# A recommender tower on one core: ten tables looked up by matmul instead of six, four samples' Gram matrices per matmul with the diagonal blocks copied out and regrouped by DMA, loop unrolled

### What is the reference?

```python
B, F, D = (2048, 26, 128)
e = jnp.stack([tbl_0[ids[:, 0]], ..., tbl_25[ids[:, 25]]], axis=1)
sd = jnp.einsum('bfd,bd->bf', sparse_values, dense_features)
ss = jnp.einsum('bfd,bgd->bfg', sparse_values, sparse_values)
iu, ju = jnp.triu_indices(F, k=1)
z = jnp.concatenate([dense_features, sd, ss[:, iu, ju]], axis=1)
h = jnp.concatenate([z, r_dense_features], axis=1)       # 607 columns
h = jnp.maximum(h @ W_top1 + b_top1, 0.0)                # 512
h = jnp.maximum(h @ W_top2 + b_top2, 0.0)                # 256
y = h @ W_top3                                           # 1
```

### What was edited?

Four more of the 1000-row tables (features 14, 16, 18 and 21) are looked up by one-hot matmul, so ten are looked up and sixteen gathered. The one-hot work is done two tables at a time (512 columns an operation), in units of two chunks, in a ring of three units, and all the look-ups of a tile stand ahead of its transposes. The tables are loaded in turn through three staging places. In `vectors` the four samples of one matmul lie in four column groups of 32, and samples in pairs of neighbours; a matmul moves 4 x 27 columns. Each of the four diagonal 32x27 blocks of a batch of four matmuls is copied in one piece into `grams` (ScalarE two, VectorE two), with four PSUM banks for the products. Once a tile's sixteen batches are there, 36 DMAs gather the needed rows into three chunks of 128 rows in `pairs`, so layer 1 has three chunks of pair rows instead of six. The layers of a tile run in the next one: layer 1 after the first half of its Gram products, layer 2 after the second half's transposes. All engines' loops are unrolled.

```diff
-LOOKED_UP = [2, 4, 6, 7, 8, 10]
+LOOKED_UP = [2, 4, 6, 7, 8, 10, 14, 16, 18, 21]
-RING = 2
+RING = 3
+COLUMNS = 32
+CGROUPS = P // COLUMNS
+RUN = TILE // CGROUPS
+BANKS = 4
+BQ = 4
+BATCHES = RUN // BQ
+KC = 3
+ROWS = [2, 5, 8, 11, 14, 18, 20, 24, 26]
...
-        vectors = sb("vectors", [P, TILE, SLOT], F32)
+        vectors = sb("vectors", [P, RUN // 2, CGROUPS * COLUMNS, 2], F32)
...
+        def regroup(queue, t, cgroups):
+            for c in cgroups:
+                for n, r in enumerate(ROWS):
+                    queue.dma_start(pairs[FIRST[n]:FIRST[n] + r, :, c * RUN:(c + 1) * RUN],
+                                    grams[c * COLUMNS:c * COLUMNS + r, KC * n:KC * n + KC, :]
+                                    ).then_inc(regrouped, 16)
...
         @block.sync
+            for t in range(tiles):
+                if t > 0:
+                    grams_ready(sp, t - 1)
+                    regroup(sp, t - 1, range(CGROUPS))
+                    if t + 1 < tiles:
+                        load_x(t + 1)
+                    store(t - 1)
...
         @block.tensor
+                for q in range(BQ):
+                    s = k * BQ + q
+                    last = nc.tensor.matmul(ps_g[k % BANKS][:, q, :], vectors[:, s // 2, :, s % 2],
+                                            slots[:, :, s // 2, 0:VECTORS, s % 2], start=True, stop=True)
...
+            for t in range(tiles):
+                for pair in range(LB):
+                    if t == 0:
+                        pe.wait_ge(lo_made, 2 * pair + 2)
+                    look_up(t, pair)
+                turn(t, 0)
+                for k in range(BATCHES // SUBS):
+                    multiply(t, k)
+                if t > 0:
+                    layer1(t - 1)
+                turn(t, 1)
+                if t > 0:
+                    layer2(t - 1)
+                for k in range(BATCHES // SUBS, BATCHES):
+                    multiply(t, k)
+                    if t > 0 and k == BATCHES * 3 // 4 - 1:
+                        layer3(t - 1)
+            layer1(tiles - 1)
+            layer2(tiles - 1)
+            layer3(tiles - 1)
...
         @block.scalar
+            def gram_out(t, k):
+                act.wait_ge(products, t * BATCHES + k + 1)
+                if t > 0:
+                    act.wait_ge(regrouped, t * MOVES * 16)
+                for c in range(0, CGROUPS, 2):
+                    frm, to = gram_places(k, c)
+                    last = nc.scalar.copy(to, frm)
+                last.then_inc(act_grams, 1)
...
+            def round_pairs(t):
+                act.wait_ge(regrouped, (t + 1) * MOVES * 16)
+                nc.scalar.copy(pairs_hi[:], pairs).then_inc(pairs_hi_out, 1)
...
         @block.vector
+                for c in range(UC):
+                    chunk = n * UC + c
+                    last = nc.vector.tensor_scalar(onehot[:, unit % RING, c, :, :], spread[:, 2 * pair:2 * pair + 2, :],
+                                                   rown_sb[:, chunk:chunk + 1], None, ALU.is_equal)
```

More of the change, by code:

```diff
@@ L41, with unit_of, block_of, turned_block @@
 CHUNKS = 8
-HALVES = 2
-HC = CHUNKS // HALVES
-RING = 2
-LB = -(-NL // 2)
+UNITS = 4
+UC = CHUNKS // UNITS
+RING = 3
+LB = NL // 2
 GB = -(-NG // 4)
 BLOCKS = LB + SUBS * GB
[L55 to L102, removed]
+KC = 3
+ROWS = [2, 5, 8, 11, 14, 18, 20, 24, 26]
+FIRST = [sum(ROWS[:n]) for n in range(len(ROWS))]
+MOVES = CGROUPS * len(ROWS)
+STAGES = 3
+STAGE = CHUNKS * P
+STEPS = M1 + M2 + 1
 def gathers(g):
     return range(4 * g, min(4 * g + 4, NG))
-STEPS = M1 + M2 + 1
+def unit_of(t, pair, n):
+    return (t * LB + pair) * UNITS + n
+def block_of(t, b):
+    return t * BLOCKS + b
+def turned_block(t, u, g):
+    return block_of(t, LB + u * GB + g)
+def uses_before(bank, block):
+    return (block - bank + 1) // 2
+def by_scalar(t, b):
+    return b < LB or block_of(t, b) % 2 == 0
 def build_dlrm_tower(nc, ids, looked_ids, dense, tables, small_tables, w1_pairs, w1_dense, b1, w2, b2, w3, eye,
@@ L174, in build_dlrm_tower @@
[L174 to L177, removed]
+        sizes = [VECTORS * RUN, KC * TILE, 2 * TILE, TILE]
+        work = sb("work", [P, sum(sizes)], F32)
@@ L218, in build_dlrm_tower, with item_wd, item_w2, step_of @@
         stored = sem("stored")
-        y_sent = sem("y_sent")
+        def item_wd():
+            return NL
+        def item_w2():
+            return NL + 1
+        ITEMS = NL + 3
+        def step_of(t, step):
+            return t * STEPS + step
+        def regroup(queue, t, cgroups):
[4 more added lines that the diff above has]
+                                    ).then_inc(regrouped, 16)
+        def grams_ready(queue, t):
+            queue.wait_ge(act_grams, BATCHES * (t + 1))
+            queue.wait_ge(dve_grams, BATCHES * (t + 1))
+            if t > 0:
+                queue.wait_ge(pairs_hi_out, t)
+                queue.wait_ge(pairs_split, t)
         block = ctx.enter_context(nc.Block())
@@ L236, in load_dense @@
[L236 to L246, removed]
@@ L248, in _, with load_ids @@
-            sp.sem_inc(y_sent, FREE)
-            load_idx(0, 0, 0)
-            load_spread(0, 0)
+            by_place = ids.rearrange("(t c u q) f -> c u q t f", t=tiles, c=CGROUPS, u=SUBS)
+            def load_ids(first, end, into):
+                for c in range(CGROUPS):
+                    for u in range(SUBS):
+                        to = idx[c * COLUMNS:(c + 1) * COLUMNS, first * SUBS + u:(end - 1) * SUBS + u + 1:SUBS, :]
+                        sp.dma_start(to, by_place[c, u, :, first:end]).then_inc(into, 16)
@@ L278, in _ @@
[L278 to L285, removed]
-            load_next(0, 2, 1)
-            with sp.Fori(0, tiles - 3) as t:
-                load_next(t, 3, 0)
-                load_next_spread(t, 3)
-                load_next_dense(t, 3)
-                store(t, 1)
-                load_next(t, 3, 1)
@@ L293, in _ @@
-            store(0, tiles - 2)
-            store(0, tiles - 1)
+                if l >= STAGES:
+                    sp.wait_ge(lo_made, l - STAGES + 1)
+                sp.dma_start(staged[l % STAGES].rearrange("p (c d) -> p c d", c=CHUNKS), small_tables[:, l]
+                             ).then_inc(staged_in[l % STAGES], 16)
+                if l == 2:
+                    load_ids(1, tiles, ids_in)
+            load_x(0)
+            load_x(1)
+            n = item_wd()
+            sp.wait_ge(lo_made, n - STAGES + 1)
@@ L296, in _ @@
+            for t in range(tiles):
[5 more added lines that the diff above has]
+                    store(t - 1)
+            grams_ready(sp, tiles - 1)
+            regroup(sp, tiles - 1, range(0, CGROUPS // 2))
+            store(tiles - 1)
+            sp.wait_ge(stored, 16 * tiles)
         @block.gpsimd
         def _(pool):
-            with pool.Fori(0, tiles) as t:
-                for u in range(SUBS):
-                    pool.wait_ge(idx_in[u], t * 16 + 16)
-                    pool.wait_ge(rows_used[u], t + FREE)
-                    pool.sem_inc(gathering, 1)
-                    for n, f in enumerate(GATHERED):
-                        nc.gpsimd.indirect_dma_start(
-                            rows[u][:, n, :], None, tables[f],
-                            bass.IndirectOffsetOnAxis(ap=idx[u][:, f:f + 1], axis=0),
-                        ).then_inc(rows_in[u][n // 4], 16)
+            for n in range(tiles * SUBS):
+                t, u = divmod(n, SUBS)
+                if n == 0:
+                    pool.wait_ge(first_ids_in, 16 * CGROUPS * SUBS)
+                if n == SUBS:
+                    pool.wait_ge(ids_in, 16 * CGROUPS * SUBS)
+                if t > 0:
+                    for bank in range(2):
+                        pool.wait_ge(turned[bank], uses_before(bank, turned_block(t - 1, u, GB)))
+                for v, f in enumerate(GATHERED):
+                    nc.gpsimd.indirect_dma_start(
+                        rows[u][:, v, :], None, tables[f],
+                        bass.IndirectOffsetOnAxis(ap=idx[:, n, f:f + 1], axis=0),
+                    ).then_inc(rows_in[u][v // 4], 16)
@@ L332, in turn, with bank_free, look_up @@
-            def turn(t, some):
-                for u, g in some:
-                    b = gathered_block(u, g)
-                    each = 16 * len(gathers(g))
-                    pe.wait_ge(rows_in[u][g], t * each + each)
-                    bank_free(t, b)
+            def bank_free(number):
+                if number >= 2:
+                    pe.wait_ge(vectors_out[number % 2], number // 2)
+            def look_up(t, pair):
+                number = block_of(t, pair)
+                bank_free(number)
+                for n in range(UNITS):
+                    unit = unit_of(t, pair, n)
+                    pe.wait_ge(onehot_made, unit + 1)
+                    for c in range(UC):
+                        for h in range(2):
+                            l, chunk = 2 * pair + h, n * UC + c
```

(211 more changed lines are left out.)

545 lines of the change are left out of this document (165 added, 380 removed).

### What does the profiler show before the change?

How to read it: one execution, slowest core, us unless ns; L and a number is a source line. 1 busy time by engine, 2 the same in 40 slices (tenths; PEclk the granted TensorE clock), 3 DMA queues, 4 the chain that set the end, 5 groups by cost and what they waited for, 6 DMA issues and landing times.

```text
span 513.8 us, 9569 instructions
## 1 busy us (share of the span) xinstructions
PE 403.2 (78%) x2992; PEld 385.1 (75%) x2992; DVE 300.2 (58%) x888; ACT 342.8 (67%) x1142; POOL 319.8 (62%) x324
## 2 busy tenths in 40 slices
PE   0464867997589978897899967897779967897767
PEld 0463757996589968896899957896779957896766
DVE  0793755953766636855557536765557546765451
ACT  0363599359972799448992799548992699548942
POOL 5757877777776477737776477747877477730000
PEclk9987688998989968998689979999799979999779
DMA  4955221252223412242122611252112321210000
GB/s 69 364 214 113 52 53 51 54 113 64 50 52 59 89 47 52 51 83 66 47 57 56 92 47 47 51 75 80 44 52 59 94 52 51 51 31 0 0 1 1
DMA packets 22395, 34.54 MB, mean 67 GB/s; under 512 B 8424, under 2 KB 16240, under 8 KB 22256
## 3 DMA queue, kind: packets, MB, share of 16 engines
q0 software_dynamic: 10240, 20.99, 15.6%
q1 hardware_dynamic: 11712, 13.40, 12.2%
q10 hardware_dynamic: 432, 0.00, 0.0%
HBM read 34.37 MB, written 0.01 MB: 67 GB/s over the span
## 4 chain that ended last, share of the span: by engine, by line
PE 43%; ACT 36%; issue 9%; DMA 4%; DVE 4%; POOL 3%; SPq 1%; ACTq 0%; DVEq 0%
ACT work L533 26%; PE ps_h L373 7%; PE ps_g L359 7%; PE ps_h L377 7%; PE ps_h L374 7%; ACT work L539 6%; PE ps_v L340 5%; PE ps_v L325 5%; PE ps_v L326 5%; DMA vectors<-in_small_tables 3%; POOL rows L305 3%; ACT vectors L520 2%; DVE work L674 2%; DMA rows<-in_tbl,idx 2%; ACT pairs_hi L548 1%
## 5 line engine op out<-in xcount | busy, mean ns | idle before, releaser
L305 POOL DMA_INDIRECT rows<-in_tbl,idx x320 | 319.6, 999 | 135.5 <-issue 101.9
L533 ACT COPY work<-ps_g 32x48 f32<-32x48 f32 x752 | 176.7, 235 | 20.7 <-PE ps_g L359 8.5
L359 PE MATMUL ps_g<-vectors 128*128 128x104 f32 x1024 | 153.7, 315 | 35.5 <-ACT work L539 24.4
L359 PEld LDWEIGHTS ps_g<-vectors 128*128 128x128 f32 x1024 | 145.8, 228 | 45.3 <-ACT work L539 30.4
L645 DVE TENSOR_SCALAR onehot<-spread,rown_sb 128x256 fp32r<-128x256 int32 x384 | 118.3, 375 | 14.6 <-DMA rown_sb<-in_row_numbers 14.4
L325 PE MATMUL ps_v<-onehot,table_hi 128*128 128x256 f32 x384 | 99.1, 295 | 23.6 <-DVE table_lo L735 18.4
L674 DVE COPY work<-ps_g 32x48 f32<-32x48 f32 x272 | 66.5, 244 | 67.5 <-PE ps_g L359 63.5
L326 PE MATMUL ps_v<-onehot,table_lo 128*128 128x256 f32 x384 | 97.4, 290 | 0.0
L325 PEld LDWEIGHTS ps_v<-onehot,table_hi 128*128 128x128 f32 x384 | 76.7, 200 | 24.8 <-DVE table_lo L735 18.4
L520 ACT COPY vectors<-ps_v 128x512 f32<-128x512 f32 x56 | 62.0, 1107 | 31.0 <-PE ps_v L326 24.7
L326 PEld LDWEIGHTS ps_v<-onehot,table_lo 128*128 128x128 f32 x384 | 76.8, 200 | 0.0
(11 more groups left out here) (46 smaller groups left out, 294.7 us busy)
## 6 DMA issues: line engine op xcount, KB each, us to landing
spread<-in_looked_ids SPq DMA_DIRECT2D x8, 768.0 KB
rows<-in_tbl,idx POOLq DMA_INDIRECT x320, 2.5
vectors<-in_small_tables SPq DMA_DIRECT2D x4, 512.0 KB, 11.8
work<-in_w_pairs SPq DMA_DIRECT2D x1, 1536.0 KB, 16.5
rows<-in_small_tables SPq DMA_DIRECT2D x2, 512.0 KB, 13.0
x<-in_dense SPq DMA_DIRECT2D x8, 128.0 KB
wd_raw<-in_w_dense SPq DMA_DIRECT2D x1, 512.0 KB, 10.7
w_raw<-in_w SPq DMA_DIRECT2D x1, 512.0 KB, 11.9
```

The source lines that it names most:

```text
L305: nc.gpsimd.indirect_dma_start(rows[u][:, n, :], None, tables[f], bass.IndirectOffsetOnAxis(ap=idx[u][:, f:f + 1], axis=0),).then_inc(rows ...
L359: last = nc.tensor.matmul(ps_g[k % 2][:, q, 0:QUAD * MOVING], vectors[:, s:s + QUAD, :].rearrange("p s v -> p (s v)"), vectors[:, s:s + QU ...
L533: last = nc.scalar.copy(*share(u, k, s, g))
```

### How fast was the old version?

| | before |
|---|---|
| median of three runs | 516.13 us |
| span of the profiled execution | 513.8 us |
| TensorE matmul busy | 403.2 us (78%) |
| ScalarE busy | 342.8 us (67%) |
| GpSimd busy | 319.8 us (62%) |
| VectorE busy | 300.2 us (58%) |
| indirect gathers (L305) | 320, mean 999 ns |
| chain that ended last | PE 43%, ACT 36%, issue 9% |

### Faster or slower?

The kernel now needs 22.6% more time.

The kernel after takes 632.52 us (median of four runs, 630.14 to 634.1) beside 516.17 us for the kernel before on the same chip: ratio 1.226, 95% interval 1.223 to 1.230. It is slower by 116 us, and the time lies far above the range.

The account below looks back on a forecast made before the run. The prediction took ScalarE's copies to bound the Gram stage before and TensorE after, VectorE the look-ups; stages summed to 56.2 us a tile, saving near 2 us on each of seven tiles, with start and end about even: 500 us, range 474 to 527.

Parts of the forecast that it names:

- The prediction's sum of a tile: Steady loop, one tile: look-ups 23, transposes 4.7 and 3.2, Gram 16.6, layers 8.7, together 56.2 us against 58.1 before.
- the rivals: Strongest way to lose: 36 regrouping transfers at 1 us delay next Gram copies some 5 us; about 537 us; slower: 0.21.
- the stages before it: Ahead of a tile's Gram stage: look-ups about 23 us, set by VectorE, and the first transpose half 4.7 us.
- start and end: Outside the loop: ten tables through three staging places lengthen the start, shorter layer 1 shortens the end; about even.
- ScalarE's Gram copies set the Gram stage: Kernel before: a Gram batch takes ScalarE about 3.4 us, TensorE 2.03 us; ScalarE sets the stage, roughly 28 us a tile.
- the 108-element copies: Gram stage: 32 copies replace 94 on ScalarE a tile, 0.3 to 0.35 us each; stage falls to TensorE's 16.6 us.
- The look-up stage: Start of each tile: seventeen one-hot units of two 512-wide operations, each twice 0.308 us; about 23 us, set by VectorE.
- Block copies: Copies that gate the transposes, done in two halves: 1.1 us each, making the halves cost 4.7 and 3.2 us.

### Why was the prediction wrong?

**The main cause.** The change ends each tile's Gram products with 36 small on-chip transfers on the sync engine's queue. They are issued one behind the other: 0.83 us each even when nothing is in their way, 38.1 us in all in a tile beside which the next tile's row numbers are loaded, and the last has landed 41.5 us after the first was started. The next tile's Gram copies may not start before, but TensorE reaches that stage some 22 us after the last tile's end. It fills four spare banks and then stands for 18.2 us. With 32 of the 36 transfers left out the kernel takes 513.4 us, not 632.5: 119 us less, beside a loss of 116 us. Of these, 104 us are in the loop and 13 us at the end.

**Bytes or number.** It is the number of transfers. With one row in each, a fourteenth of the pieces, the kernel still takes 604.0 us (a single run) and a transfer 0.68 us where nothing else is loaded, so the bytes are worth some 28 us. With half of them on ScalarE's queue and every byte moved, it takes 547.4 us.

The Trainium skill, "DMA: Bandwidth & Descriptors", section "Issuing engines are not separate DMA queues", says that starting DMAs from several engines only saves the sequencer's time to start them, which is usually small beside the DMA. The runs agree that this time is what a second queue saves; but here it is not small: 0.83 us for a transfer that has landed 2.0 us after its start, and 29.8 us for 36 in a row. The Trainium skill, "DMA: Bandwidth & Descriptors", section "Rules for kernel authors", advises joining small transfers into large ones, since below 64 KB one mostly pays overhead. These have 1.5 to 19.5 KB, and the 0.68 us of a one-row transfer against 0.83 us agrees.

**The step that failed.** The prediction's sum of a tile (look-ups, transposes, Gram, layers, 56.2 us, and 500 us for the kernel) had no term for the regrouping at all. It stood only among the rivals, at 1 us a transfer, with some 5 us of wait a tile and 537 us. The 1 us came out (38.1 / 36 = 1.06 us), but by luck: it is a mean of 29 transfers at 0.7 to 0.9 us and seven at 1.1 to 2.8 us beside the reload of the row numbers, and the prediction had no such slowing. The wait was mis-sized: 36 such transfers and their landing end 41.5 us after the tile, TensorE comes to the Gram stage after 22 us and its four banks last 4 us more, so 16 us of wait follow, and 18.2 us were measured with the copies that come after. The prediction had priced the stages before it at 28 us (23 of look-ups and 4.7 of transposes), by engine times that came out shorter, and left the landing out. A shorter look-up stage made the wait longer, since the transfers ran beside it. A second step failed with it: start and end were called about even, and are 35.9 us longer together, of the 117.4 us by which the profiled executions differ; the loop has the other 81.5 us.

**What the wait cost besides.** The granted clock was 1.00 (2.4 GHz) in the 4.00 us of Gram matmuls ahead of the wait. It averaged 0.60 over the 18.1 us in which TensorE stood and 0.59 over the 7.3 us behind, between its two levels of 1.2 and 2.4 GHz. The sixteen Gram matmuls behind the wait took 6.69 us, where sixteen took 4.00 us ahead of it.

**A second wait, hidden behind the first.** The reload of the row numbers, from which the next tile's one-hot columns are made, is 1.28 MB instead of 0.77 MB. It is issued only when a tile's look-ups are done, and takes about 20 us to land. VectorE meets it in program order ahead of the layer-1 splits that TensorE needs. In the changed kernel almost nothing shows (1.7 us behind the start), since the regrouping is later still; with 32 of the 36 transfers left out, VectorE waits 6 to 8 us a tile for the reload. That is why leaving them out gave 513.4 us and not the 480 to 495 us expected; with the reload left out as well, the kernel takes 476.1 us. The reload also slows the transfers: without it they take 29.8 us, not 38.1, and the kernel with all 36 of them takes 567.0 us (a single run).

**What was right.** The prediction said that ScalarE's Gram copies set the Gram stage of the kernel before. A stretch of that stage there agrees: ScalarE is busy for 14.0 of 15.0 us, TensorE for 10.1 (window and length, busy time of TensorE's matmuls and weight loads, VectorE, ScalarE and GpSimd, granted clock, DMA share, GB/s).

```profile
303.00:318.00 15.00, 10.11 (x68) 9.55 (x68) 9.54 (x38) 14.03 (x59) 11.95 (x11) 0.80 0.17 45
```

The change does take this away: where nothing makes it wait, a batch of four matmuls goes at TensorE's pace (eight in 7.8 us), and the 108-element copies are cheaper than forecast, 0.238 and 0.269 us where 0.3 to 0.35 were estimated. The look-up stage was put at 23 us for 34 one-hot operations of 512 columns; at the 0.616 us that the prediction took for one, they add up to 20.9 us, and they measure 15.8 us, 0.465 us each. So it is not VectorE that sets this stage, as the prediction had it: in the kernel after, TensorE's look-up matmuls fill all of its 19.0 us, and VectorE is busy for 16.1 of them:

```profile
249.80:268.80 19.00, 19.00 (x166) 19.00 (x165) 16.12 (x37) 3.07 (x7) 9.43 (x9) 1.00 0.20 47
```

Block copies take 0.61 us, not 1.1. With 32 of the 36 transfers and the reload left out, a tile takes 49.9 us, not the 56.2 forecast and not the 58.4 of before, and the kernel 476.1 us, 7.5% under the kernel before. The granted clock is part of it: 1.00 over the loop of that run, 0.92 over the loop of the kernel before. So the engines' side of the forecast erred on the slow side, and the transfers took more than all of it.

**The start and the end.** The loop starts 22 us later than before: the first one-hots run at 26.0 us, not 14.4, behind the larger row numbers; ten tables pass through three staging places; and ScalarE waits 9 us for the layer-1 weights, which are loaded only when the tables have left their staging places. These are readings of the trace; no run changed the start by itself, and 20 to 22 us of it stay in every variant. The end is 13.6 us longer, by the last tile's regrouping: 18 transfers on each of two queues, 17 us with the landing. With four transfers a tile instead of 36 it is as short as before (20.3 against 19.8 us).

**Whether the change can pay.** With everything still computed, half of the transfers on ScalarE's queue and the reload in five pieces, the kernel takes 520.9 us, 1.2% slower than before (0.9 to 1.4%). Most of the loss is undone, but the issue time then falls on ScalarE, and the trace shows TensorE waiting up to 2.4 us for a late block copy of ScalarE's. Fewer, larger regrouping transfers were not tried, so whether they would bring it under the kernel before stays open.

### What carries over to other kernels?

Count DMA issues on a queue as work of an engine: number times the issue time read from a trace, plus one landing, and set it against the time until the first reader comes; a faster engine stage brings that reader earlier. When a transfer replaces many small copies, its row belongs in the sum of the tile, not among the risks. Where two transfers hide one behind the other, leaving out one shows only the difference to the next: leave out both to see what the engines need.

### What did the runs show of the hardware?

An on-chip transfer of 2 to 26 partition rows with three pieces of 256 bytes a row held the queue that issues it for 0.7 to 0.85 us; 36 of them took 29.8 us, and 36 of one row each 24.5 us. The nine loads of layer-1 weights from memory by the same queue, with the same numbers of rows, took 3.20 us, 0.36 us each; what makes the difference was not tried. Beside a 1.28 MB broadcast load on the other queue, single issues grew to 1.1 to 2.8 us, and those of one row to 1.3 to 1.9 us. Two queues issued at the full rate side by side: 18 transfers in 14.9 us on one while the other issued its 18.
